# Windowed attention and MLP in fp32: five convolution taps as TensorE products with diagonal weights, attend products of 66 columns, and another sharing of taps and weight pieces

**Profile.** The page is one execution under the profiler, slowest core; times in us unless marked ns, Lnnn a source line. Parts: engine busy times, 40 slices in busy tenths (PEclk is TensorE's granted clock), DMA queues, the critical chain, the costliest instruction groups (busy, mean ns, idle before and its releaser), DMA issues.

```text
span 548.1 us, 10087 instructions; the slowest of 8 cores (543.1 to 548.1 us)
## 1 busy us (share of the span) xinstructions
PE 484.4 (88%) x3324; PEld 465.2 (85%) x3324; DVE 339.4 (62%) x923; ACT 312.3 (57%) x692; POOL 303.0 (55%) x406
## 2 busy tenths in 40 slices
PE   2488888888878776999999999999999999999991
PEld 1377777777777776999999999999999999999991
DVE  4769999999889674235365274374474845745324
ACT  1368889888789743454443543544545445455540
POOL 1988888888654202455365465554654646546451
PEclk9979999999999987999999999999999999999996
DMA  8253555554322412101011020020020200000000
GB/s 205 56 165 87 122 128 117 120 126 108 90 68 68 121 28 82 29 1 32 0 40 45 1 83 2 1 86 1 2 85 0 77 2 1 26 1 27 1 26 22
DMA packets 21012, 31.24 MB, mean 57 GB/s; under 512 B 2430, under 2 KB 11774, under 8 KB 20960
## 3 DMA queue, kind: packets, MB, share of 16 engines
q1 hardware_dynamic: 20960, 30.60, 20.9%
HBM read 16.48 MB, written 6.89 MB: 43 GB/s over the span
## 4 chain that ended last, share of the span: by engine, by line
PE 65%; DVE 19%; ACT 4%; issue 4%; DMA 3%; POOL 2%; SPq 1%; DVEq 0%; ACTq 0%; POOLq 0%
PE bank L572 26%; PE bank L585 26%; DVE conv L793 5%; DVE nscore L834 4%; PE bank L525 4%; PE bank L431 2%; PE bank L548 2%; ACT prob L684 2%; DVE x_in L858 1%; DVE k_all L816 1%; PE bank L465 1%; PE bank L551 1%; DMA wv<-in_wqkv 1%; DMA q_stack<-q_lo 1%; DVE bank L803 1%
## 5 line engine op out<-in xcount | busy, mean ns | idle before, releaser
L1051 POOL TENSOR_TENSOR k_room<-x_in,h_hi 128x392 fp32r<-128x392 f32 (+2 forms) x144 | 147.9, 1027 | 147.8 <-ACT x_in L722 143.1
L719 ACT ACTIVATE h_hi<-bank,vecs 128x392 fp32r<-128x392 f32 (+2 forms) x144 | 80.4, 559 | 164.8 <-PE bank L572 164.7
L572 PE MATMUL bank<-z_hi,w1h 128*128 128x392 f32 (+2 forms) x288 | 96.2, 334 | 3.5 <-DVE z_lo L937 3.5
L572 PE MATMUL bank<-z_lo,w1h 128*128 128x392 f32 (+2 forms) x288 | 94.6, 328 | 0.0
L572 PE MATMUL bank<-z_hi,w1l 128*128 128x392 f32 (+2 forms) x288 | 94.4, 328 | 0.0
L585 PE MATMUL bank<-h_hi,w2h 128*128 128x392 f32 (+2 forms) x288 | 93.7, 325 | 0.0
L585 PE MATMUL bank<-h_hi,w2l 128*128 128x392 f32 (+2 forms) x288 | 93.5, 325 | 0.0
L585 PE MATMUL bank<-k_room,w2h 128*128 128x392 f32 (+2 forms) x288 | 93.4, 324 | 0.0
L722 ACT ACTIVATE x_in<-bank,vecs 128x392 f32<-128x392 f32 (+2 forms) x144 | 79.3, 551 | 0.0
L495 PE MATMUL bank<-vt,probt 98*98 98x98 f32 x576 | 63.0, 253 | 0.0
L684 ACT ACTIVATE prob<-nscore,nmax 98x196 f32<-98x196 f32 x144 | 57.8, 452 | 6.9 <-DVE nmax L834 6.1
(11 more groups left out here) (106 smaller groups left out, 878.9 us busy)
## 6 DMA issues: line engine op xcount, KB each, us to landing
x_in<-in_xa SPq DMA_DIRECT2D x12, 294.0 KB, 5.2
k_room<-k_all SPq DMA_DIRECT2D x24, 147.0 KB, 2.5
relu_d<-relu SPq DMA_DIRECT2D x24, 147.0 KB, 3.6
proj_in<-relu_d SPq DMA_DIRECT2D x9, 392.0 KB, 3.8
q_stack<-q_hi SPq DMA_DIRECT2D x24, 98.0 KB, 2.0
y<-in_xr SPq DMA_DIRECT2D x4, 392.0 KB, 5.2
out<-r SPq DMA_DIRECT2D x4, 392.0 KB, 2.7
y<-in_xr SPq DMA_DIRECT2D x4, 336.0 KB, 3.6
```

Source lines behind the costliest of these rows:

```text
L572: mm = pe.matmul(hid[f % 2][:, 0:T], w[:, k, f * P:(f + 1) * P], x[:, k, :], start=n == 0, stop=n == 3 * KT - 1)
L719: act.activation(h_hi[:, b % HRING, 0:T], hid[f % 2][:, 0:T], ACT.Gelu, bias=col("b1", f)).then_inc(a_g, 1)
L1051: pool.tensor_tensor(h_lo[:, b % HRING, 0:T], h_f[b % 3][:, 0:T], h_hi[:, b % HRING, 0:T].bitcast(F32), ALU.subtract).then_inc(g_hl, 1)
```

**Timings so far.**

| what | value |
|---|---|
| median of the runs | 550.05 us |
| the profiled execution's own time | 549.88 us |
| its span in the profile, slowest core | 548.1 us |
| spans of the eight cores | 543.1 to 548.1 us |
| mean granted TensorE clock of the cores | 0.962 to 0.982 |
| TensorE, VectorE, ScalarE, GpSimd busy | 88%, 62%, 57%, 55% |
| one ScalarE tap product (L653), mean | 459 ns |
| one GpSimd tap product (L1005), mean | 524 ns |

**Reference program.**

```python
feat = chunks[0]
for i in range(NH):
    if i > 0:
        feat = feat + chunks[i]
    qkv = _conv1x1(feat, Wqkv[i], bqkv[i])
    q, k, v = jnp.split(qkv, [KEY_DIM, 2 * KEY_DIM], axis=1)      # 16, 16, 64 channels
    q = conv_5x5_depthwise(q, Wdw[i]) + bdw[i][None, :, None, None]
    attn = jnp.einsum('bcn,bcm->bnm', q, k) * SCALE + bias[i]     # 196 x 196
    attn = jax.nn.softmax(attn, axis=-1)
    feat = jnp.einsum('bdm,bnm->bdn', v, attn).reshape(Bw, D, H, W)
    feats.append(feat)
src2 = _conv1x1(jax.nn.relu(jnp.concatenate(feats, axis=1)), Wproj, bproj)
x = _layernorm_cf(src + src2, norm1_w, norm1_b)
h = _conv1x1(jax.nn.gelu(_conv1x1(x, Wfc1, bfc1), approximate=False), Wfc2, bfc2)
return _layernorm_cf(x + h, norm2_w, norm2_b)
```

**Patch.** VectorE takes 12 taps instead of 15, GpSimd 8 instead of 5, and the last 5 taps are TensorE products of the padded q with diagonal weight matrices, added up in PSUM; ScalarE copies the sum with the convolution's bias to SBUF, and VectorE's third tap adds onto it. ScalarE makes the five diagonals from a 128 x 128 identity, once a head. The attend products move 66 columns (64 and the row sums) instead of 98. The weight pieces go 3 in turn 0, 1 in each of the ten turns behind it and 4 in the last, with other staging tiles; the second residual is loaded after the last split.

```diff
-DVE_TAPS, POOL_TAPS = 15, 5
-TAPS_BY = {-1: 7, 0: 11, 1: DVE_TAPS}
-ACT_TAPS_AT = (-2, -1, -1, 0, 1)
+DVE_TAPS, POOL_TAPS, PE_TAPS = 12, 8, 5
+TAPS_BY = {-1: 5, 0: 9, 1: DVE_TAPS}
+SUM_AT = -1
+DIAG_AT = {0: (0,), 1: (1,), 2: (2,), 3: (3, 4)}
+PIECES_AT = [3] + [1] * (TURNS - 2) + [4]
...
-        DV, MOVED = D + 2, HALF
+        DV = D + 2
+        MOVED = DV
...
-        stage = [t[:, 0:PIECE] for t in (*z, r, sq)]
+        stage = [t[:, 0:PIECE] for t in (z[1], r, sq2, y[1])]
...
+            await_(s_eye0, 1)
+            sp.dma_start(ident, ident_in[:, :]).then_inc(s_eye, 16)
+            sp.dma_start(eye[HALF:P, HALF:P], ident_in[0:P - HALF, 0:P - HALF]).then_inc(s_eye, 16)
...
-                    residual(1)
...
+            await_(g_split, len(pieces))
+            residual(1)
...
+            def conv_sum(t):
+                pe.wait_ge(a_q, t.t + 1)
+                pe.wait_ge(a_dg, PE_TAPS * (t.head + 1))
+                for n in range(PE_TAPS):
+                    mm = pe.matmul(front[:, 0:N], diag[:, n, :], tap_of(DVE_TAPS + POOL_TAPS + n), start=n == 0, stop=n == PE_TAPS - 1)
+                mm.then_inc(p_tap, 1)
...
-                    pe.wait_ge(a_q, t.t + 1)
+                    pe.wait_ge(a_ps, t.t + 1)
...
                     turn_back((s - TURN_LAG) // 2)
+                if t and k == Q_AT:
+                    conv_sum(t)
...
-            def tap_product(t, n):
-
-                if n == 0 and t.t == 0:
-
+            def diagonal(head, n):
+                if head == 0 and n == 0:
+                    act.wait_ge(s_eye, 32)
                     act.wait_ge(s_setv, 1)
-                if n < 2 and t.t > 0:
-
-                    act.wait_ge(g_conv, t.t * POOL_STEPS)
-                if n >= 2:
-                    act.wait_ge(g_conv, t.t * POOL_STEPS + added_by("act", n - 2))
-                act.wait_ge(a_q, t.t + 1)
-                k = DVE_TAPS + POOL_TAPS + n
-                act.activation(win(tap_act[n % 2][:, :]), tap_of(k), ACT.Copy, scale=col("dw", t.head * TAPS + k)).then_inc(a_tap, 1)
+                elif n == 0:
+
+                    act.wait_ge(p_tap, GROUPS * head)
+                act.activation(diag[:, n, :], eye[:, :], ACT.Copy, scale=col("dw", head * TAPS + DVE_TAPS + POOL_TAPS + n)).then_inc(a_dg, 1)
+
+            def copy_sum(t):
+                act.wait_ge(p_tap, t.t + 1)
+                act.activation(conv_pe[:, :], front[:, 0:N], ACT.Identity, bias=col("bdw", t.head)).then_inc(a_ps, 1)
...
+            for n in range(PE_TAPS):
+                diagonal(0, n)
             for s in range(FIRST_STEP, LAST_STEP):
                 t, k = front_of(s)
                 if 0 <= s < UNITS:
                     exps(s)
                 if t and k == Q_AT:
                     copy_q(t)
+                if t and k == SUM_AT:
+                    copy_sum(t)
                 if t and k in K_AT:
                     copy_k(t, K_AT.index(k))
                 if t and k in V_AT:
                     copy_v(t, V_AT.index(k))
-                for n in range(ACT_TAPS if t else 0):
-                    if k == ACT_TAPS_AT[n]:
-                        tap_product(t, n)
+                for n in DIAG_AT.get(k, ()) if t and t.g == GROUPS - 1 and not t.last else ():
+                    diagonal(t.head + 1, n)
...
                 for k in range(a, b):
-                    if k >= 2:
-                        dve.wait_ge(v_conv, t.t * CONV_STEPS + k - 1)
-                    out, w = conv[k % 2][:, :], col("dw", t.head * TAPS + k)
+                    if k == 1 or k >= 3:
+                        dve.wait_ge(v_conv, t.t * CONV_STEPS + max(k - 1, 1))
+                    out, w = conv[0 if k < 2 else (k + 1) % 2][:, :], col("dw", t.head * TAPS + k)
                     if k == 0:
-                        ins = dve.tensor_scalar(win(out), tap_in_psum(k), w, col("bdw", t.head), ALU.mult, ALU.add)
-                    elif k == 1:
                         ins = dve.tensor_scalar(win(out), tap_in_psum(k), w, None, ALU.mult)
+                    elif k == 2:
+                        dve.wait_ge(a_ps, t.t + 1)
+                        ins = dve.scalar_tensor_tensor(win(out), tap_in_psum(k), w, win(conv_pe[:, :]), ALU.mult, ALU.add)
...
-                        dve.wait_ge(g_split, len(pieces))
+                        dve.wait_ge(g_split, 1)
                         proj_split(0)
...
-                for kind, n in POOL_ORDER:
-                    if kind == "own":
-                        k = DVE_TAPS + n
-                        out, w = tap if n else conv_pool, col("dw", t.head * TAPS + k)
-                        pool.tensor_tensor(win(out[:, :]), tap_of(k), w.unsqueeze(2).broadcast_to([P, WR, WR]), ALU.mult).then_inc(g_conv, 1)
-                        if n:
-                            pool.wait_ge(g_conv, done + added_by("own", n) - 1)
-                            pool.tensor_tensor(conv_pool[:, :], conv_pool[:, :], tap[:, :], ALU.add).then_inc(g_conv, 1)
-                    else:
-                        pool.wait_ge(a_tap, t.t * ACT_TAPS + n + 1)
-
-                        pool.wait_ge(g_conv, done + added_by("act", n) - 1)
-                        pool.tensor_tensor(conv_pool[:, :], conv_pool[:, :], tap_act[n % 2][:, :], ALU.add).then_inc(g_conv, 1)
+                for n in range(POOL_TAPS):
+                    k = DVE_TAPS + n
+                    out, w = tap[n % 2] if n else conv_pool, col("dw", t.head * TAPS + k)
+                    if n >= 3:
+
+                        pool.wait_ge(g_conv, done + 2 * n - 3)
+                    pool.tensor_tensor(win(out[:, :]), tap_of(k), w.unsqueeze(2).broadcast_to([P, WR, WR]), ALU.mult).then_inc(g_conv, 1)
+                    if n:
+                        pool.wait_ge(g_conv, done + 2 * n)
+                        pool.tensor_tensor(conv_pool[:, :], conv_pool[:, :], tap[n % 2][:, :], ALU.add).then_inc(g_conv, 1)
```

More of the change, by code:

```diff
@@ L89 @@
 FIRST_STEP, LAST_STEP = Q_AT - UPT, UNITS + FEAT_LAG + 1
-DVE_TAPS, POOL_TAPS = 15, 5
-TAPS_BY = {-1: 7, 0: 11, 1: DVE_TAPS}
-ACT_TAPS_AT = (-2, -1, -1, 0, 1)
+DVE_TAPS, POOL_TAPS, PE_TAPS = 12, 8, 5
+TAPS_BY = {-1: 5, 0: 9, 1: DVE_TAPS}
+SUM_AT = -1
+DIAG_AT = {0: (0,), 1: (1,), 2: (2,), 3: (3, 4)}
 Q_SPLIT_AT = 3
[L96 to L101, removed]
+CONV_STEPS, POOL_STEPS = DVE_TAPS + 2, 2 * POOL_TAPS - 1
+PIECES_AT = [3] + [1] * (TURNS - 2) + [4]
 LN0_PROJ, LN0_STATS, LN0_SQUARE = UNITS - 4, (UNITS - 3, UNITS - 1, UNITS + 1), UNITS - 2
@@ L124 @@
 ALL_TURNS = [Turn(t) for t in range(TURNS)]
-def added_by(kind, n):
-    before = POOL_ORDER[:POOL_ORDER.index((kind, n)) + 1]
-    return sum(1 if k == "act" or m == 0 else 2 for k, m in before)
 def front_of(step):
@@ L180, in build @@
         vecs = sb("vecs", [P, NVEC])
-        ident = sb("ident", [HALF, HALF])
+        eye = sb("eye", [P, P])
+        ident = eye[0:HALF, 0:HALF]
         small = sb("small", [P, 12])
@@ L190, in build @@
         conv = [sb(f"conv{b}", [P, N]) for b in range(2)]
-        conv_pool, tap = sb("conv_pool", [P, N]), sb("tap", [P, N])
-        tap_act = [sb(f"tap_act{b}", [P, N]) for b in range(2)]
+        conv_pool = sb("conv_pool", [P, N])
+        tap = [sb(f"tap{b}", [P, N]) for b in range(2)]
+        diag, conv_pe = sb("diag", [P, PE_TAPS, P]), sb("conv_pe", [P, N])
         q_hi, q_lo = (sb(n, [P, N], F32R) for n in ("q_hi", "q_lo"))
@@ L248, in build @@
         hid, acc, stat_bank = (bank[3], bank[1]), (front, qps), (bank[0], bank[2])
-        s_const, s_tab = sem("qkv_weights_loaded"), sem("bias_ident_loaded")
+        s_const, s_tab = sem("qkv_weights_loaded"), sem("bias_loaded")
         s_gate, v_gate = sem("sync_waited"), sem("vector_waited")
@@ L265, in build @@
         a_qp, a_q, a_k, a_v = sem("q_padded"), sem("q_copied"), sem("k_copied"), sem("v_copied")
-        a_tap = sem("tap_product")
+        p_tap, a_dg, a_ps = sem("tap_sum"), sem("diag_made"), sem("tap_sum_copied")
+        s_eye0, s_eye = sem("eye_zeroed"), sem("ident_loaded")
         a_e, a_pt, a_r = sem("exp_done"), sem("probt_copied"), sem("relu_done")
@@ L311, in build @@
                 pieces.append((src[:, c:c + PIECE], fl[0][:, c:c + PIECE], fl[1][:, c:c + PIECE]))
-        PER_TURN = -(-len(pieces) // (TURNS - 3))
+        assert sum(PIECES_AT) == len(pieces)
         @block.sync
@@ L376, in _ @@
             sp.dma_start(nbias[:, :, :, :].rearrange("p a b c -> p (a b c)"), bias[:, :]).then_inc(s_tab, 16)
-            sp.dma_start(ident[:, :], ident_in[:, :]).then_inc(s_tab, 16)
             load_x(2, 0)
-            for n in range(PER_TURN):
+            for n in range(PIECES_AT[0]):
                 load_piece(n)
@@ L389, in _ @@
                     load_x(t.g, t.head + 1)
-                for n in range(PER_TURN * (t.t + 1), min(PER_TURN * (t.t + 2), len(pieces))):
+                for n in range(sum(PIECES_AT[:t.t + 1]), sum(PIECES_AT[:t.t + 2])):
                     load_piece(n)
@@ L469, in transposes @@
                 if unit == 0:
```

(7 more changed lines are left out.)

**After the run.** The kernel now needs 2.2% more time.

The changed kernel takes 561.95 us (561.66 to 562.29, 4 runs) against 550.24 us before, a ratio of 1.0217 with a 95% interval of 1.0196 to 1.0239, which reaches just below 2%. The profiled execution has a span of 560.0 us on its slowest core (556.5 to 560.0 over the cores).

A forecast was written before the change was run, and what follows sets the result against it. The prediction took TensorE as the fullest engine of the attention turns: a turn of 13.5 us saves 0.77 us on eleven turns, 8.5 us, and longer turns 0.5 us more, making 541 us, range 534.5 to 550.

The forecast's parts named there:

- The step that failed: Attention turn: each engine's work added over the whole turn, TensorE fullest at 12.4 to 13.7 us, turn taken as 13.5 us.
- The third tap's wait: Attention turn: VectorE's third tap now waits for ScalarE's copy of the tap sum; no time was given.
- VectorE's relief: Attention turn: VectorE loses three taps of 0.41 us, 1.2 us a turn, leaving 12.1; not paid out whole.
- The turns that are not steady: Attention stage: turns longer than the steady one lose some of their excess, 0.5 us more off the kernel.
- The attend products: TensorE in attention: 48 attend records a turn at 80 to 107 ns each, against 107 before, 0 to 1.3 us less.
- The way to the other side: Attention turns: attend records stay at 107 ns, tap sum delays the score product behind it; turn 14.7 us, kernel 553 us.
- What was right: Attention turn: ScalarE falls from 12.7 to 11.4 us, and GpSimd, at 11.6 before, stays below 11.

**Why the prediction was wrong.**

The prediction was 541 us, with 534.5 to 550 as the range; measured were 561.95 us against 550.24 before, 2.2% slower. The attention stage is twelve turns, one for each head and group of windows, and a turn is six steps that every engine walks in the same order. The steady turn was forecast to fall from 14.26 to 13.5 us and rose to 15.49.

- **The main cause.** The five diagonal products and the tap that takes their sum lie on the turn's path. VectorE adds the sum at its third tap, but the sum is ready only after the q product, the transposes and attend products that stand next in TensorE's list, the five products and one more copy: VectorE waits 2.06 us in each turn, and the next score read stands behind it. With the sum taken at the seventh tap instead, and nothing else changed, the turn fell to 14.71 us, 0.78 of the 1.23 us lost, and the kernel to 555.14 us, about half of its loss. The rest is the products' own time: with four of the five left out as well, the turn fell by another 0.98 us to 13.73 us and the kernel to 546.1 us, below the kernel before.
- **The step that failed** is the one from busy times to the turn. The prediction added the work of each engine over the whole turn (TensorE 12.4 to 13.7 us, VectorE 12.1), took the fullest and gave the waits almost nothing. The sums were nearly right: TensorE worked 13.64 us and VectorE 12.46 in a turn of 15.50. But the new work falls into two of six steps. There TensorE already has the q products, and from the score product ahead of them to the second one behind took 5.28 us before, 6.85 in the changed kernel and, with the sum at the seventh tap, 5.98 us, with no gap on TensorE for 5.2 us of it. A gap of TensorE in another step does not help these two.
- **The third tap's wait** was named, and no time was put down for it. Its measured length is 2.06 us; taking it away was worth 0.78 us a turn.
- **VectorE's relief.** Three taps of 0.41 us fewer were to bring most of 1.2 us. The four other steps of the turn shortened only from 8.98 to 8.65 us, 0.33 us: of the three taps one stood there, and the other two stood in the steps where VectorE now waits.
- **The turns that are not steady.** The prediction took 0.5 us more off, as turns longer than the steady one would lose some of their excess. The eleven turns of the kernel before were 2.0 us above eleven steady ones, those of the changed kernel 1.0 us below, so this term was 3 us, part of it from a lower clock in one turn of the kernel before.
- **The attend products.** 80 to 107 ns a record were estimated; it is 104 ns, near the end of no gain. The kernel before with this part alone took 550.13 us against 549.22 alongside, so it gave nothing. The Trainium skill, "TensorE: Matmul & The Clock Gate", section "LDWEIGHTS (loading the stationary operand)", has a load's time go with the weight columns alone; by its formula 98 columns are an estimated 82 ns. The trace has 96 ns a load in the stream, and agrees that moving fewer columns does not shorten it.
- **The way to the other side** that was named (attend unchanged, the tap sum delaying the score product behind it, 14.7 us and 553 us) is the one that came, and it was too small: its turn is that of the kernel with the sum at the seventh tap (14.71 us), and the wait of VectorE comes on top. No working stood behind the 14.7 us, so that the two agree so closely is in part luck; and by the prediction's own count, 0.43 us on eleven turns, 14.7 us gives about 555 us and not 553. The order of TensorE's list, which showed this way, was no part of the sum.
- **What was right:** ScalarE (12.7 to 11.8 us a turn, 11.4 forecast) and GpSimd (11.6 to 10.0) were relieved about as forecast. Neither is what the turn waits for: no GpSimd step is on the chain of waits of a steady turn, and of ScalarE's only the copy of the sum.

What stays open: with the sum at the seventh tap and the products moved behind the next score product the steady turn was shorter (14.45 us against 14.71) but the kernel no faster (555.36 us against 555.14). In three of its turns a score product waited for a stacking transfer, 3.8 us in all over steady turns; why was not tested. Of the loss, 1.8 us lies behind the last turn, where four weight pieces are split and the second residual is loaded later; no run took this apart. Products spread over the later steps of the turn, where TensorE has gaps of 0.4 to 0.7 us ahead of score products, were not tried.

**What to carry to other kernels.**

Where engines walk a common list of steps, price new work in the step that it lands in: follow its inputs and its first reader through the order of each engine, and ask what stands behind a waiting instruction. A sum over the period finds only an engine that is full everywhere. Give a result that arrives late to the last reader that can take it, and before narrowing a matrix product look whether its weight load is already as long.

**What the runs showed of the hardware.**

- VectorE did not pass a waiting instruction: it stood idle from 104.17 to 106.23 us ahead of the tap that waits for the sum, although from 105.91 us on the score product whose read stands further down its list was done; that read began at 107.56 us, after three taps and an addition. The Trainium skill, "TensorE: Matmul & The Clock Gate", section "Architectural detail: the array is 16× 32×32, not 1× 128×128", says the same: the queues of ScalarE and VectorE are strictly first in, first out.
- Attend records of 98x98 weights: 107 ns with 98 moved columns (42.8 us for 400 of them between 60 and 180 us), 104 with 66 (39.0 us for 376).
- The granted TensorE clock fell to 0.50, the level of 1.2 GHz, for some microseconds before the steady turns in every kernel traced here. In the kernel with the sum at the seventh tap it stood at 0.50 from 38 to 46 us, behind 4 us in which TensorE was busy for 1.96, and the turn from 37.02 to 55.73 us took 18.71 us, against 14.71 for a steady one. In the changed kernel it was 0.50 from 24 to 30 us and 0.60 from 34 to 38; it was full from 38 us on, and the turn from 37.90 us took 15.22 us. So the kernels' times differ by some microseconds that the steady turns do not show; why the clock fell for longer in one run than in another was not tested.
